# Moving the first cross attention's context keys and values into the linear attention of a two-layer decoder kernel

## The chip, the cores and the metric

The kernel runs on one core of a Trainium2 chip, in one launch. The metric is the device time of that launch in microseconds (us). The profiled execution also has a span, from the first to the last instruction that the profiler recorded; the time is a little longer than the span.

The engines run their own instruction streams and meet only at semaphores: TensorE (PE in the profile; its weight loads are PEld), VectorE (DVE), ScalarE (ACT), GpSimd (POOL) and SyncE (SP), which here only issues DMAs.

## The reference

x is 2 batches of 512 tokens with 128 features, the context is 2 batches of 32 tokens with 128 features. There are two layers of three sublayers, each added to its input and followed by a layer norm. The change is in the first two sublayers:

```python
# sublayer 0: linear attention with 16 heads of 8 features ("flow" form)
q, k = sigmoid(q), sigmoid(k)                       # v stays as it is
sink_incoming   = 1 / sum((q + EPS) * (k.sum(2) + EPS), -1)
source_outgoing = 1 / sum((k + EPS) * (q.sum(2) + EPS), -1)
conserved_sink, conserved_source = ...              # the same sums with k, q weighted
source_competition = softmax(clip(conserved_source, -1, 1)) * n
kv  = einsum('bhnd,bhnm->bhdm', k, v * source_competition[..., None])
out = einsum('bhnd,bhdm->bhnm', q * sink_incoming[..., None], kv) * sigmoid(conserved_sink)[..., None]
x = layernorm(x + out @ proj_w.T + proj_b)

# sublayer 1: cross attention of x to the context, 16 heads
q = x @ Wq.T + bq
k = ctx @ Wk.T + bk        # does not depend on x
v = ctx @ Wv.T + bv        # does not depend on x
x = layernorm(x + softmax(q k^T / sqrt(8)) v @ Wo.T + bo)
```

Behind them come an 8-bit feed-forward net, and in the second layer causal attention, a cross attention of the same kind (with keys and values of its own from the same context), and a ternary feed-forward net. The change does not touch these.

## The kernel before

Everything fits on the chip; weights and inputs are loaded at the start. The order of the work is written out by hand: there is one instruction stream for each engine, and `sem(name)` with `wait_ge` is the only thing that orders one engine against another. So an engine does exactly what its stream says next, and a wait holds all that stands behind it on that engine. Both batches (b = 0, 1) of 512 tokens (4 tiles of 128) are worked through with one batch on PE while another engine has the other. PSUM has 8 banks of 512 columns, named by hand: `bank(n)`, `ps[:, n, ...]`.

**The linear attention** on PE: projections (`gates`, `values`), transposes (`by_token`), then small products with a moving side of 16 columns (`denominators`, `weighted_sums`, L1234; `conserved`, L1245), then `key_values(0)`, `conserved(1, 0)`, `key_values(1)` (L1251, L1252, 128 columns), `linear_out(0)`, `linear_out(1)` (L1257), and the output projection (`attention_tail`, L1076, L1086). DVE works between these: `con_clipped` (L861), the weighting of the values (L868, L869, `vcomp_ready`), `kvm` and `fa` (L874 to L880), `ATT` (L883).

**The context's keys and values** of both cross attentions (n = 0 is the first, n = 1 the second) are made behind `attention_tail(0)`: two matmuls of 64 columns into bank 7 (L1294, `xk_psum`) and four of 128 columns into bank 6 (L1298, `xv_psum`). ACT copies the keys to `xk` with their bias (L621) and the values of n = 1 to `vrow` (L624). The values of n = 0 stay in bank 6 until DVE adds their bias.

**The block forms.** A cross attention multiplies the queries by a block matrix of keys, so DVE spreads them: `block_keys(n)` writes `KB` (L813, two instructions, `kb_ready`), `block_values(n)` writes `vrow` for n = 0 (L822) and `VB` (L826, two instructions, `vb_ready`). For n = 0 both are called behind the first layer norm and behind `int8_scales` of the two weights of the feed-forward net (L790 to L793).

**The layer norm** behind a sublayer: DVE takes the statistics, POOL the power -0.5 (L443), ACT applies it to batch 0 (L539, `ln_applied0`), DVE to batch 1 (L738, `ln_applied1`).

**The first cross attention** on PE starts with `keep_warm` (L1092: matmuls of 512 columns of the identity, whose result nobody reads), then:

```python
keep_warm(bank(3), 14)
transpose_x(l, 0)
keep_warm(bank(3), 3)
queries(l, n, 0)
keep_warm(bank(3), 2)
pe.wait_ge(sem("kb_ready"), n + 1)
pe.wait_ge(sem("vb_ready"), B * (n + 1))
pe.wait_ge(sem("masks_ready"), n + 1)
pe.wait_ge(sem("rep_ready"), 1)
transpose_x(l, 1)
scores(0)
queries(l, n, 1)
keep_warm(bank(7), 2)
scores(1)
```

`transpose_x` is L1104, `queries` L1067, `scores` L1118 with the masks of L1121. `transpose_x(1, 1)` also waits for `ln_applied1`. Behind the scores DVE takes each head's maximum (L755, `xneg`) and splits it (L764, L765, `NS`); PE transposes `NS` (L1128). `masks_ready` and `rep_ready` come from POOL (L436, L424). POOL's stream behind the first layer norm is: integers of the two int8 weights (L460, L464), copies (L473 to L478), the second mask (L483, L484), the ternary integers once their scales are there (`ternary_scales`, in the cross attention), and only then the second layer norm.

## Time and profile before

| | us |
|---|---|
| time, three executions | 285.08, 282.31, 285.00 (median 285.0) |
| the profiled execution: time | 281.84 |
| the profiled execution: span | 280.0 |
| PE busy in the span | 195.4 (70%) |
| DVE busy in the span | 172.9 (62%) |
| ACT busy in the span | 118.9 (42%) |
| POOL busy in the span | 82.4 (29%) |
| mean granted TensorE clock, of full speed | 0.807 |

The rows and the sum below are of the profiled execution, which is the fastest of the four: it lies 3.2 us under the median of the three. Busy shares are means over a span whose stages have different limits; what counts for a change is which engine waits for which at its place.

### The profile page before, as it was taken

The page shows a single profiled execution, that of the slowest core. Times are in us where ns is not written, and L with a number is a line of the kernel's source. Part 1 is how long each engine was busy: PE and PEld are TensorE (multiplying, and loading weights), DVE is VectorE, ACT ScalarE, POOL GpSimd, SP SyncE. Part 2 cuts the span into 40 slices and gives each one's busy share as a digit, 9 for nine tenths or more (in the row PEclk, how much of TensorE's full clock was granted, in tenths as well). Part 3 has the DMA queues.
Part 4 walks back from the last instruction along what each step waited for, and adds up shares of the span by engine and source line. Part 5 has one row for each costly group of instructions (what it writes and reads, how often), then busy time and mean ns, then how long its engine had stood idle before and what let it go on. Part 6 is the DMA issues. An engine that isn't in the chain of part 4 may idle for free.

```text
span 280.0 us, 4799 instructions
## 1 busy us (share of the span) xinstructions
PE 195.4 (70%) x1908; PEld 120.7 (43%) x1908; DVE 172.9 (62%) x428; ACT 118.9 (42%) x184; POOL 82.4 (29%) x124
## 2 busy tenths in 40 slices
PE   8899996788845055833788888897777998224560
PEld 3699982544631042511334444443354636111340
DVE  0523368473669896566966877871128534889894
ACT  3711024044256503520157766778753261217652
POOL 8134017952620456901322122122004100410002
PEclk9975599599965655885569999999999999857555
DMA  6990000000000000689690000000000000000002
GB/s 190 380 214 21 0 4 0 0 2 2 0 0 1 1 0 4 225 145 226 184 125 1 3 4 4 4 1 3 4 2 0 2 2 0 0 0 0 2 1 75
DMA packets 12246, 12.84 MB, mean 46 GB/s; under 512 B 1552, under 2 KB 11280, under 8 KB 12224
## 3 DMA queue, kind: packets, MB, share of 16 engines
q1 hardware_dynamic: 11712, 12.44, 18.4%
q8 instruction: 15, 0.25, 0.4%
q0 software_dynamic: 512, 0.10, 0.2%
q14 instruction: 7, 0.06, 0.1%
HBM read 8.77 MB, written 3.67 MB: 44 GB/s over the span
## 4 chain that ended last, share of the span: by engine, by line
PE 40%; DVE 33%; DMA 7%; POOL 6%; ACT 6%; issue 5%; SPq 2%; POOLq 0%; DVEq 0%; ACTq 0%
PE ps L1440 7%; DMA KU<-bounceK 3%; DVE stats L724 3%; PE ps L1418 2%; PE ps L1245 2%; DVE negm L977 2%; PE ps L1118 2%; POOL rstd L443 2%; DMA K<-in_consts 2%; DVE negm L980 2%; DMA QS<-NSTA 2%; PE ps L1234 2%; DVE hmax L919 2%; DVE X L738 2%; ACT X L539 2%
## 5 line engine op out<-in xcount | busy, mean ns | idle before, releaser
L443 POOL TENSOR_TENSOR rstd<-varp,half 128x4 f32<-128x4 f32 x12 | 12.2, 1020 | 89.9 <-DVE varp L732 89.9
L671 ACT ACTIVATE HH<-ps 128x1024 f32<-128x1024 f32 x20 | 20.4, 1023 | 15.1 <-PE ps L1374 15.1
L1389 PE MATMUL ps<-KU,QS 48*128 48x512 bf16 (+3 forms) x128 | 17.8, 346 | 10.8 <-DMA KU<-bounceK 9.1
L975 DVE TENSOR_REDUCE negm<-ps 128x2 f32<-128x1024 f32 x16 | 19.2, 1218 | 9.4 <-PE ps L1374 9.4
L671 ACT ACTIVATE KU<-ps 128x1024 f32<-128x1024 f32 x20 | 20.2, 1027 | 9.6 <-PE ps L1374 9.6
L1374 PE MATMUL ps<-cornerB,pickrowsB 64*128 64x128 bf16 (+1 forms) x320 | 22.4, 220 | 0.0
L1418 PE MATMUL ps<-QS,KU 51*128 51x512 bf16 (+3 forms) x128 | 15.9, 311 | 7.0 <-DVE negm L980 4.5
L539 ACT ACTIVATE X<-RES,nbias,rstd 128x128 f32<-128x128 f32 x24 | 9.9, 481 | 25.0 <-POOL nbias L446 25.0
L527 POOL DMA_DIRECT2D QS<-NSTA x16 | 9.3, 582 | 33.7 <-ACT NSTA L666 33.7
L1374 PEld LDWEIGHTS ps<-cornerB,pickrowsB 64*128 64x128 bf16 x320 | 15.7, 104 | 8.0 <-issue 2.5
L1092 PE MATMUL ps<-identB 128*128 128x512 bf16 x64 | 16.4, 379 | 0.0
L977 DVE TENSOR_REDUCE negm<-ps 128x2 f32<-128x768 f32 x16 | 15.3, 954 | 1.8 <-PE ps L1374 1.5
L1104 PE MATMUL ps<-K,X 128*128 128x128 f32 x32 | 6.8, 352 | 13.5 <-ACT X L539 9.1
L1440 PE MATMUL ps<-HH,VA 128*32 128x512 f32 (+3 forms) x128 | 13.9, 465 | 2.8 <-ACT KU L671 2.0
L989 DVE RECIPROCAL rz<-ps 128x16 f32<-128x16 f32 x8 | 2.1, 258 | 20.5 <-PE ps L1451 20.5
L755 DVE TENSOR_REDUCE xneg<-ps 128x64 f32<-128x2048 f32 x4 | 9.2, 2292 | 8.5 <-PE ps L1121 8.5
L1440 PE MATMUL ps<-KU,VA 128*32 128x256 f32 (+3 forms) x128 | 13.0, 442 | 1.6 <-ACT KU L671 1.6
L1389 PEld LDWEIGHTS ps<-KU,QS 48*128 48x128 bf16 x128 | 4.7, 98 | 19.0 <-issue 13.8
L738 DVE TENSOR_SCALAR X<-RES,mv,rstd 128x128 f32<-128x128 f32 x24 | 9.5, 457 | 4.5 <-POOL rstd L443 4.5
L452 POOL TENSOR_TENSOR XB<-X,R 128x512 f32<-128x512 f32 x8 | 10.1, 1265 | 5.6 <-DVE X L738 5.6
L1104 PEld LDWEIGHTS ps<-K,X 128*128 128x128 f32 x32 | 4.5, 174 | 16.0 <-ACT X L539 10.6
L724 DVE BATCH_NORM_STATS2 stats<-RES 128x6 f32<-128x128 f32 x48 | 10.5, 280 | 0.4
(243 smaller groups left out, 477.9 us busy)
## 6 DMA issues: line engine op xcount, KB each, us to landing
QS<-bounceQ SPq DMA_DIRECT2D x4, 288.0 KB, 6.1
KU<-bounceK SPq DMA_DIRECT2D x4, 288.0 KB, 7.6
K<-in_consts SPq DMA_DIRECT2D x1, 836.0 KB, 12.5
W<-in_wT SPq DMA_DIRECT2D x1, 832.0 KB, 8.5
bounceQ<-scratch SPq DMA_DIRECT2D x2, 384.0 KB, 5.8
bounceK<-scratch SPq DMA_DIRECT2D x2, 384.0 KB, 6.1
R<-in_rows SPq DMA_DIRECT2D x1, 704.0 KB, 9.4
XTQ<-in_xT SPq DMA_DIRECT2D x1, 512.0 KB, 3.4
```

The lines of the kernel that those rows point to most:

```text
L443: power = nc.gpsimd.tensor_tensor(rstd[:, sl], varp[:, sl], half[:, sl], ALU.pow)
L539: last = nc.scalar.activation(X[(l + 1) % 2][:, t, :], RES[:, t, :], ACT.Identity, bias=nbias[:, t:t + 1], scale=rstd[:, t:t + 1])
L671: nc.scalar.activation(probabilities(m), banks(place2(m)).rearrange("p a b -> p (a b)"), ACT.Exp, scale=SCALE).then_inc(sem("aexp_ready"), 1)
L724: last = nc.vector.bn_stats(stats[:, t, :], RES[:, t, :])
L738: last = nc.vector.tensor_scalar(X[(l + 1) % 2][:, t, :], RES[:, t, :], mv[:, t, 0:1], rstd[:, t:t + 1], ALU.subtract, ALU.mult)
L975: last = nc.vector.tensor_reduce(negm[:, t0 + 3, h:h + 2], s, AX.X, ALU.max, negate=True)
L977: nc.vector.tensor_reduce(negm[:, t0 + 2, h:h + 2], s[:, :, 0:3 * P], AX.X, ALU.max, negate=True)
L1092: mm(split(dst, P), identB[:, :], identB[:, :].unsqueeze(1).to_broadcast([P, 4, P]), start=True, stop=True)
L1374: last = mm(o[:, :, HALF * a:HALF * (a + 1)], pickrowsB[half, 2 * which + a, :], cornerB[half, 2 * which + a, :].unsqueeze(1).to_broadcast ...
L1389: mm(s[:, u, at:at + P * (i + 1)], QS[rows, pair, tile(t0 + i)], KS[rows, pair, t0 * P:(t0 + i + 1) * P], start=at == 0, stop=False, skip_ ...
L1418: mm(s[:, u, at:at + P * (TB - i)], KS[rows, pair, tile(t0 + i)], QS[rows, pair, (t0 + i) * P:(t0 + TB) * P], start=at == 0, stop=False, s ...
L1440: last = mm(bank(6)[EW * j:EW * (j + 1), i * P:S], VA[:, b * TB + i, g * QUAD % H + j, :], p[:, c:c + P * (TB - i)], start=(i == 0), stop= ...
```

## The change

`context_values(0)` (the two value matmuls of n = 0) and `context_keys()` (the two key matmuls, for n = 0 and 1) now stand between `conserved(0, 0)` and `key_values(0)` on PE; `context_values(1)` stays behind `attention_tail(0)`. They write the same banks 6 and 7, at columns beside what DVE has read by then (`con_clipped`). On DVE `block_keys(0)` and `block_values(0)` now stand between the weighting of the values and `kvm`. ACT copies the keys behind `comp` and ahead of `fa`. Since banks 6 and 7 are needed again, `linear_out(b)` waits for the readers of the context's results: `vb_ready` 1 for b = 0, `xk_ready` 2 for b = 1.

```diff
@@ ScalarE @@
                 nc.scalar.activation(comp[:, b, :], con_in[:, b, :], ACT.Exp, bias=eps1[:, 0:1]).then_inc(sem("comp_ready"), 1)
+            act.wait_ge(sem("xk_psum"), 2)
+            for n in range(2):
+                nc.scalar.activation(xk[:, n, :], ps[:, 7, n * 64:n * 64 + 64], ACT.Identity,
+                                     bias=C[:, 3:4] if n == 0 else 0.0).then_inc(sem("xk_ready"), 1)
...
-            for n in range(2):
-                act.wait_ge(sem("xk_psum"), 2)
-                nc.scalar.activation(xk[:, n, :], ps[:, 7, n * 64:n * 64 + 64], ACT.Identity,
-                                     bias=C[:, 3:4] if n == 0 else 0.0).then_inc(sem("xk_ready"), 1)
             act.wait_ge(sem("xv_psum"), 2 * B)
-            nc.scalar.copy(vrow[:, 1, :, :], split(ps[:, 6, B * D:2 * B * D], D)).then_inc(sem("xv_saved"), 1)
+            nc.scalar.copy(vrow[:, 1, :, :], split(ps[:, 6, D:(B + 1) * D], D)).then_inc(sem("xv_saved"), 1)
@@ VectorE @@
-                    dve.wait_ge(sem("xv_saved"), 1)
-                    step(nc.vector.tensor_tensor(vrow[:, 0, :, :], split(ps[:, 6, 0:B * D], D),
+                    dve.wait_ge(sem("xv_psum"), B)
+                    step(nc.vector.tensor_tensor(vrow[:, 0, :, :], split(ps[:, 6, D:(B + 1) * D], D),
...
                 nc.vector.tensor_tensor(v, v, heads(comp[:, b, :]), ALU.mult).then_inc(sem("vcomp_ready"), 1)
+            block_keys(0)
+            block_values(0)
...
-            block_keys(0)
-            block_values(0)
             cross(1, 0)
@@ TensorE @@
+            def context_keys():
+                pe.wait_ge(sem("con_clipped"), B)
+                for n in range(2):
+                    mm(ps[:, 7, n * 64:n * 64 + 64], w(f"xk{n}"), CT[:, :], start=True, stop=True).then_inc(sem("xk_psum"), 1)
+
+            def context_values(n):
+                if n == 0:
+                    pe.wait_ge(sem("con_clipped"), 1)
+                    pe.wait_ge(sem("w_loaded"), 16)
+                    pe.wait_ge(sem("ctx_loaded"), 16)
+                    pe.wait_ge(sem("ctxrep_ready"), 1)
+                for b in range(B):
+                    mm(ps[:, 6, tile(1 + b)], CR[:, b, :, :].rearrange("p a k -> p (a k)"), w(f"xv{n}"),
+                       start=True, stop=True).then_inc(sem("xv_psum"), 1)
+
             def linear_out(b):
+                pe.wait_ge(sem(("vb_ready", "xk_ready")[b]), b + 1)
                 pe.wait_ge(sem("kvm_ready"), b + 1)
...
             pe.wait_ge(sem("ones_set"), 1)
+            context_values(0)
+            context_keys()
             pe.wait_ge(sem("v_biased"), B)
             key_values(0)
...
             attention_tail(0)
-            pe.wait_ge(sem("ctx_loaded"), 16)
-            for n in range(2):
-                mm(ps[:, 7, n * 64:n * 64 + 64], w(f"xk{n}"), CT[:, :], start=True, stop=True).then_inc(sem("xk_psum"), 1)
-            pe.wait_ge(sem("ctxrep_ready"), 1)
-            for n in range(2):
-                for b in range(B):
-                    mm(ps[:, 6, tile(2 * n + b)], CR[:, b, :, :].rearrange("p a k -> p (a k)"), w(f"xv{n}"),
-                       start=True, stop=True).then_inc(sem("xv_psum"), 1)
...
+            context_values(1)
```

PE in the linear attention, before: `conserved` (L1245), `key_values` (L1251, L1252), `linear_out` (L1257), the output projection, then all of the context's matmuls (L1294, L1298) ahead of the first `keep_warm` (L1092).

```order
L1245 MATMUL ps<-wcon,scratch 128x16 x8
L1251 MATMUL ps<-HH 128x128 x4
L1252 MATMUL ps<-compsum,ones 128x16
L1245 MATMUL ps<-wcon,scratch 128x16 x4
L1251 MATMUL ps<-HH 128x128 x4
L1252 MATMUL ps<-compsum,ones 128x16
L1257 MATMUL ps<-kvm,XTQ 128x128 x8
L1076 MATMUL ps<-K,ATT 128x128 x8
L1086 MATMUL ps<-W,ATTT 128x128 x8
L1294 MATMUL ps<-CT,W 128x64 x2
L1298 MATMUL ps<-W,CR 128x128 x4
L1092 MATMUL ps<-identB 128x512 x14
```

The same stretch of PE in the changed kernel, where L1266 makes the values, L1257 the keys and L1273 is `linear_out`.

```order
L1245 MATMUL ps<-wcon,scratch 128x16 x8
L1266 MATMUL ps<-W,CR 128x128 x2
L1257 MATMUL ps<-CT,W 128x64 x2
L1251 MATMUL ps<-HH 128x128 x4
L1252 MATMUL ps<-compsum,ones 128x16
L1245 MATMUL ps<-wcon,scratch 128x16 x4
L1251 MATMUL ps<-HH 128x128 x4
L1252 MATMUL ps<-compsum,ones 128x16
L1273 MATMUL ps<-kvm,XTQ 128x128 x8
L1076 MATMUL ps<-K,ATT 128x128 x8
L1086 MATMUL ps<-W,ATTT 128x128 x8
L1266 MATMUL ps<-W,CR 128x128 x2
```

Four matmuls of six have moved ahead of `key_values(0)`.

DVE between the first layer norm and the first maxima of the cross attention, before.

```order
L738 TENSOR_SCALAR X<-RES,mv,rstd 128x128 x4
L790 TENSOR_REDUCE wam<-KU 128x4
L792 TENSOR_SCALAR ws<-wam 128x4
L793 RECIPROCAL winv<-ws 128x4
L790 TENSOR_REDUCE wam<-KU 128x1
L792 TENSOR_SCALAR ws<-wam 128x1
L793 RECIPROCAL winv<-ws 128x1
L813 TENSOR_TENSOR KB<-K,xk 128x128 x2
L822 TENSOR_TENSOR vrow<-ps,R 128x256
L826 TENSOR_TENSOR VB<-vrow,K 128x128 x2
L755 TENSOR_REDUCE xneg<-ps 128x4x4x4
```

In the changed kernel L793 is followed by L755 there, and the five instructions of L813 to L826 stand in the linear attention, behind the weighting of the values (L869).

```order
L869 TENSOR_TENSOR HH<-HH,comp 128x512
L813 TENSOR_TENSOR KB<-K,xk 128x128 x2
L822 TENSOR_TENSOR vrow<-ps,R 128x256
L826 TENSOR_TENSOR VB<-vrow,K 128x128 x2
L876 SCALAR_TENSOR_TENSOR kvm<-ps,K 128x128
```

`kvm`, which `linear_out` needs, now comes behind them.

## Rows read from the trace of the kernel before

**Rows 1.** Engine PE's waits in the first 82 us: total, times, longest.
```profile
PE ps L1104 <- issue: 3.7, 1, 3.7
```
**Rows 2.** Timeline around that wait: start us, us, engine, line [idle before, releaser].
```profile
45.32 1.13 PE L1067 MATMUL ps<-XTQ,W 128*128 128x512 f32 x2
...
45.80 0.33 DVE L738 TENSOR_SCALAR X<-RES,mv,rstd 128x128 f32<-128x128 f32 x1
...
46.28 0.59 PE L1092 MATMUL ps<-identB 128*128 128x512 bf16 x2
...
48.51 0.16 DVE L793 RECIPROCAL winv<-ws 128x1 f32<-128x1 f32 x1
48.59 0.64 DVE L813 TENSOR_TENSOR KB<-K,xk 128x128 f32<-128x128 f32 x2
...
49.59 0.84 DVE L826 TENSOR_TENSOR VB<-vrow,K 128x128 f32<-128x128 f32 x2
...
50.54 1.08 PE L1104 MATMUL ps<-K,X 128*128 128x128 f32 x4 [3.66 <-issue]
```
**Rows 3.** The chain that ended last, both batches' scores: start us, us, what.
```profile
54.39 1.75 PE ps L1067 x2
...
56.91 0.50 PE ps L1118 x8
...
58.47 0.33 PE ps L1128 x4
```
**Rows 4.** Windows: stretch, busy us of each engine, granted clock, DMA share, GB/s.
```profile
10.00:18.00 8.00, 8.00 (x74) 7.93 (x73) 2.88 (x9) 4.30 (x8) 0.53 (x2) 1.00 1.06 298
...
19.00:35.00 16.00, 16.00 (x76) 16.00 (x76) 5.14 (x17) 1.32 (x4) 4.81 (x5) 0.50 0.16 41
...
35.00:36.00 1.00, 1.00 (x10) 0.94 (x8) 0.69 (x1) 0.00 (x0) 0.00 (x0) 0.87 0.00 0
...
49.00:55.00 6.00, 4.46 (x53) 3.54 (x54) 1.90 (x6) 0.59 (x1) 5.66 (x8) 0.50 0.00 0
...
56.00:79.00 23.00, 17.75 (x232) 10.88 (x230) 13.49 (x39) 9.03 (x15) 11.26 (x11) 1.00 0.01 1
```
**Rows 5.** The chain in the linear attention: start us, us, what.
```profile
27.14 1.89 PE ps L1251 x8
...
29.27 1.71 PE ps L1245 x8
...
33.11 2.98 PE ps L1257 x16
```
**Rows 6.** Timeline: weighting of the values, the context's matmuls, the first transposes.
```profile
26.54 0.68 DVE L869 TENSOR_TENSOR HH<-HH,comp 128x512 f32<-128x512 f32 x1
...
35.14 0.69 DVE L883 TENSOR_TENSOR ATT<-ps,fa 128x512 f32<-128x512 f32 x1 [0.66 <-PE ps L1257]
...
39.65 1.11 PE L1298 MATMUL ps<-W,CR 128*128 128x128 f32 x8
...
43.99 0.66 PE L1104 MATMUL ps<-K,X 128*128 128x128 f32 x4 [0.21 <-ACT X L539]
```
**Rows 7.** Timeline, POOL's copies that the moved steps read; the load before them.
```profile
12.25 0.53 POOL L420 COPY CR<-CT 128x128 f32<-128x128 f32 x2 [3.19 <-DMA CT<-in_ctxT]
...
18.32 0.30 POOL L423 CAST pickX<-K 128x128 bf16<-128x128 f32 x1 [5.53 <-DMA K<-in_consts]
```
**Rows 8.** Durations (ns, min/median/max) of DVE's splitting of the maxima and block values.
```profile
L765 DVE SCALAR_TENSOR_TENSOR NS<-xneg,NS x2: 224/224/224, 57.1 to 61.1; 128x64 bf16<-128x64 f32 x2
...
L826 DVE TENSOR_TENSOR VB<-vrow,K x4: 279/284/644, 49.6 to 121.1; 128x128 f32<-128x128 f32 x4
```
**Rows 9.** POOL's timeline during the cross attention.
```profile
51.87 1.49 POOL L464 TENSOR_SCALAR KU<-KU 128x512 bf16<-128x512 f32 x1
...
55.18 3.65 POOL L483 TENSOR_SCALAR KU<-KU 128x1024 f32<-128x1024 int32 x1
...
68.02 0.70 POOL L460 TENSOR_SCALAR KU<-KU,winv 128x512 f32<-128x512 f32 x1 [8.09 <-DVE winv L806]
```

More of the change, by code:

```diff
@@ L1288, in _ @@
             linear_out(1)
-            pe.wait_ge(sem("w_loaded"), 16)
             attention_tail(0)
-            pe.wait_ge(sem("ctx_loaded"), 16)
-            for n in range(2):
-                mm(ps[:, 7, n * 64:n * 64 + 64], w(f"xk{n}"), CT[:, :], start=True, stop=True).then_inc(sem("xk_psum"), 1)
-            pe.wait_ge(sem("ctxrep_ready"), 1)
-            for n in range(2):
-                for b in range(B):
-                    mm(ps[:, 6, tile(2 * n + b)], CR[:, b, :, :].rearrange("p a k -> p (a k)"), w(f"xv{n}"),
-                       start=True, stop=True).then_inc(sem("xv_psum"), 1)
+            context_values(1)
             pe.wait_ge(sem("identB_ready"), 1)
```

## The prediction, made before the changed kernel was run

> **What bounds the kernel now.** I read the waits of PE first. In the first 82 us its longest is the one ahead of L1104, 3.7 us [rows 1]. The timeline around it shows which it is [rows 2]: PE has done the first queries (L1067) and two filling matmuls by 46.28 + 0.59 = 46.87 and starts the transposes of batch 1 at 50.54. `ln_applied1`, on which these also wait, came at 45.80 + 0.33 = 46.13, so it is not that. The profile writes "issue" for the releaser, but the code has only `kb_ready`, `vb_ready`, `masks_ready` and `rep_ready` there, and DVE's second L826 ends at 49.59 + 0.84 = 50.43, just before PE starts. So PE waits for `block_values(0)`. The chain that ended last goes through the same place, and after it goes on through PE (L1104, L1118, L1067, the second L1118) [rows 3]: PE bounds this stretch, and whatever is taken from it here arrives at the end unless another engine is late.
>
> Then I read the windows for the granted clock. PE runs at 1.2 GHz (0.50) from 19 to 35.3 us and again from 49 to 55.6 us, and at 2.4 GHz between and after, up to 79 us [rows 4]. The second stretch begins 2 us into the wait. The first is odd: PE was never idle ahead of it (8.00 of 8.00 us), yet most of its work there were products of 16 columns. It ended while `linear_out` ran, after some 4 us of 128-column work with no small product between.
>
> **What is taken from the cross attention.** Four terms, all on PE and on the chain:
> - The wait itself: 3.66 us [rows 2]. With the change the waits ahead of L1104 are met when PE arrives.
> - The four transposes (L1104) took 1.08 us at 1.2 GHz; at 2.4 GHz the same four took 0.66 [rows 2, 6]: 0.42.
> - `scores(0)` went from 50.54 + 1.08 = 51.62 to 54.39, 2.77 us; `scores(1)` at 2.4 GHz from 56.91 to 58.47, 1.56 us [rows 3]: 1.21.
> - The queries of batch 1 took 1.75 us on the chain, those of batch 0 at 2.4 GHz 1.13 [rows 2, 3]: 0.62.
>
> The last three need the clock to stay up. Without the wait PE has no idle time of over 1 us from 36 us on, and I take it that it does. Sum: 5.91 us.
>
> What is late next? DVE must have ended `int8_scales` before it can take the maxima: at 48.51 + 0.16 = 48.67 [rows 2], while PE would end `scores(0)` at 46.87 + 0.66 + 1.56 = 49.1 (both shifted alike by what follows). PE is still later, by 0.4 us. DVE's first maxima (2.3 us) and their splitting (0.4) end 2.8 us behind `scores(0)`, PE's queries, ACT's copy (0.7) and `scores(1)` 3.5 us behind it: PE is later again, by 0.7. POOL ends the second mask at 59.9 and then idles 8.09 us until the ternary scales at 68.02 [rows 9]; these come 5 us earlier, POOL's own work 1 us later, which leaves it 2 us of idle time. Nobody else takes over.
>
> **What is added to the linear attention.** PE is on the chain without a gap there [rows 5], so each added matmul counts. Moved in are two value matmuls and two key matmuls. The profile shows an fp32 matmul as two records, so these are 8. At 1.2 GHz 8 records of 128 columns (L1251) take 1.89 us, 8 of 16 columns (L1245) 1.71 [rows 5]: nearly the same, the loading of the 128 weights sets it, so the keys with 64 columns lie between. 4 x 0.236 + 4 x 0.22 = 1.8 us. At 2.4 GHz 8 such records took 1.11 us in the old place (L1298) [rows 6], and that is the lower bound. But the clock rises at 35.3 us [rows 4] in the middle of `linear_out` (it starts at 33.11 and takes 2.98 [rows 5]). If it rises at the same time, 1.8 us of work are pushed behind the rise, where they take half: **+0.9 us**. That is the value that I take; the bounds are in the rivals.
>
> The waits of the moved PE steps cost nothing: DMA had brought the context at 12.25 and the last constants at 18.32 [rows 7], the other weights and rows were issued between them on the same queue, and `con_clipped` 2 is done when L869 runs (26.54 [rows 6]). The removal of the two key matmuls and of two value matmuls behind the output projection gives nothing, for `keep_warm` (L1092) fills the time up to the layer norm. It ends some 1 us before `ln_applied0` now, where it was 0.21 us [rows 6].
>
> DVE: KB can start when ACT has copied the keys, about 0.4 us behind the key matmuls at 27.14 + 1.8 = 28.9. The five instructions took 48.59 to 50.43 = 1.84 us [rows 2], so they end at 31.2. Queued behind them is `kvm(0)`, whose product took 27.14 to 29.27 [rows 5] and now ends at 28.9 + 2.1 = 31.1. `linear_out(0)` waits for it (and, new, for `vb_ready` 1), but PE is at `key_values(1)` until 34.9: 3 us of cover. Before, DVE had ended `fa(1)` at 35.14 - 0.66 = 34.48 [rows 6], 1.37 us behind the product of `key_values(1)` (PE at 33.11); now that is 34.9 + 1.4 = 36.3, while `linear_out(0)` ends at about 36.1. The cover is exceeded by 0.2 us, which batch 1 (PE until 36.09 + 0.9 = 37.0) hides. ACT's two key copies (0.5 us) stand ahead of `fa`, whose result DVE wants at 31.5.
>
> **Sum:** 0.9 - 5.9 = -5.0 us. On the profiled execution's own time: 281.84 - 5.0 = 276.8 us. On the median: 285.0 - 5.0 = 280.0. The four executions of before (mean 283.6) differ by up to 3.2 us without any edit, presumably because the clock falls and rises at other places, and the changed kernel will have such a spread of its own. 283.6 - 5.0 = 278.6; since I compare with the median I take **279.0**. No change can be told from one of under about 1% (2.9 us).
>
> **A rule against it.** DVE's splitting of the first maxima (L764, L765) moves from 56.8 to about 52 us, where POOL is in L464 and L460 instead of L483 [rows 9]. L765 took 224 ns both beside L483 and at 61.1 with POOL idle; L826 took up to 644 ns beside L464, against 279 elsewhere [rows 8]. So L765 can cost between 0 and the 1.5 us of L464, of which 0.7 is covered: 0 to +0.8. I take 0, since L765's own row shows no effect. The Trainium skill ("SBUF — State Buffer", Who interferes with whom) says that a VectorE instruction with two SBUF inputs contends with a GpSimd instruction that reads SBUF, and whoever comes second is blocked for the whole instruction. L826's row agrees, L765's beside L483 does not; by the rule the sum would be -4.2.
>
> **Rivals.**
> - *Early clock.* The added matmuls make the 128-column work ahead of `conserved(1, 0)` longer (3.9 us of weights-bound work in a row, where it was 2.1), and the clock comes up there or in `key_values(1)`. Then about 3.5 us more of PE's work go at double speed: 1.8 us less, 277.2. For it: `linear_out` was reached after such a row of work. Against it: nothing shows that 3.9 us do.
> - *Late clock.* The small products now lie 1.8 us nearer to the rise. If it comes only behind the output projection, the whole 1.8 us count, the 0.8 us saved in `linear_out` are lost, and what stands behind it doubles, some 1.7 us (four transposes as L1104's 0.66, eight records as L1298's 1.11 [rows 6]): +4.3 instead of +0.9, 282.4. That is inside 1% of the median.
> - *The wait was not `vb_ready`.* If PE was held by something else at 46.87 (the profile only says "issue"), the wait stays and 0.9 to 1.8 us are added: 286. Against it is the end of L826 0.11 us before PE's start, and that POOL's work for `masks_ready` and `rep_ready` stands ahead of all it does here.
> - *Slower: a slow cross attention.* If the longer idle time ahead of the first transposes (1 us in place of 0.21) lets the clock fall there, the cross attention, which ran at 2.4 GHz, is dearer: PE was busy for 17.75 us from 56 to 79 us [rows 4]; I put 11 of them on the chain (the rest is filling and covered work), and they double: 279 + 11 = 290. It decides if the clock is at 0.50 when `scores(0)` begins and stays there through the weighing. Against it: the fall at 49 us came with PE idle for 3.66 us, the one at 18 us with the small products, and `keep_warm` stands on both sides of this gap.
>
> **How the numbers follow.** Forecast (with a contention of 0 to 0.8 in it) 0.60; early clock 0.15; late clock 0.15; the wait stays 0.04; slow cross attention 0.06. Range: the forecast has the spread of the executions around it, 279.0 - 2 to + 2; early clock reaches 275.5, late clock 283. So 275.5 to 283.0 holds the first three less their tails. Faster by over 1% (below 282.1): nearly all of the forecast, early clock, and a third of late clock: 0.78. Within 1%: 0.15. Slower by over 1%: 0.07.
>
> **What the profile would show.** No wait of PE of over 1 us between 36 and 60 us; L1104 of batch 1 starts at about 47.8 and takes 0.66; the first maxima (L755) start at about 50.1, not 54.51, the second at about 53.5, not 58.51; `ATT` (L885) starts at about 36.3, not 35.14; the four moved matmuls take 1.8 us; clock 1.00 from 36 to 70 us; L765 at 224 ns. I would be wrong if `scores(0)` starts late for another wait, or if the clock's stretches lie otherwise later in the program, which is worth 2 to 3 us either way.

## The result, and the profile after

The changed kernel took 279.60, 273.39, 274.01 and 273.47 us: median 273.74, against 283.65 us of before (281.72 to 285.08). The ratio is 0.965 with an interval of 0.956 to 0.974, so 3.5% or 9.9 us faster. That lies below the forecast range of 275.5 to 283.0. A ratio that is given with an interval, here and below, compares only those executions of either kernel that lie within 1.5% of its shortest; medians and means are of all executions. The profile shown here is of the execution of 279.60 us, the longest of the four: its rows hold 2.2 us of the gain (281.84 to 279.60), and the rest is looked for in the experiments.

The wait is gone. PE's waits in the first 82 us of the changed kernel, to be held against [rows 1]:

```profile
PE ps L1104 <- ACT X L539: 4.4, 2, 3.3
PE ps L1165 <- DVE xz L778: 1.4, 1, 1.4
...
PE ps L1128 <- DVE NS L765: 0.7, 1, 0.7
```

The columns are the total in us, the number of waits and the longest. The 3.7 us of "issue" have left the list. Two waits for the layer norms (1.15 and 3.3 us) remain, of which the first was 0.21 us before, and the one for `NS` has grown from 0.3 to 0.7 us. The timeline at the place of [rows 2]:

```profile
49.20 0.59 PE L1092 MATMUL ps<-identB 128*128 128x512 bf16 x2
...
49.63 0.60 PE L1104 MATMUL ps<-K,X 128*128 128x128 f32 x4
...
50.16 0.50 PE L1118 MATMUL ps<-KB,XTQ 32*128 32x128 f32 x8
...
51.76 0.16 DVE L793 RECIPROCAL winv<-ws 128x1 f32<-128x1 f32 x1
51.84 2.29 DVE L755 TENSOR_REDUCE xneg<-ps 128x64 f32<-128x2048 f32 x1
```

The transposes of batch 1 follow the filling without a pause and take 0.60 us, not 1.08; the scores take 1.5, not 2.8. DVE is ready (51.92) just as the scores are: the 0.4 us by which it was to be early are used up. The first maxima (L755) start at 51.84, not at the 50.1 of the prediction, since all of this stands later by what the linear attention lost in this execution. The linear attention, for [rows 5] and the DVE rows of [rows 6]:

```profile
28.39 1.20 PE L1266 MATMUL ps<-W,CR 128*128 128x128 f32 x4
...
29.38 0.95 PE L1257 MATMUL ps<-CT,W 128*128 128x64 f32 x4
...
30.12 2.02 PE L1251 MATMUL ps<-HH 128*128 128x128 f32 x8
...
36.06 2.85 PE L1273 MATMUL ps<-kvm,XTQ 128*128 128x128 f32 x16
...
38.15 0.69 DVE L885 TENSOR_TENSOR ATT<-ps,fa 128x512 f32<-128x512 f32 x1 [0.56 <-PE ps L1273]
```

The four matmuls took 28.39 to 30.12 = 1.73 us, forecast 1.8. `ATT` starts 3.0 us later than before. Only part of that is the change's, for PE is 1.4 us late already where the new work begins (28.39; before, `key_values(0)` began at 26.98). The windows say why, against [rows 4] (columns as there, the granted clock third from the end):

```profile
10.00:17.00 7.00, 7.00 (x63) 6.75 (x61) 2.63 (x7) 4.30 (x8) 0.53 (x2) 1.00 1.05 305
17.00:18.00 1.00, 1.00 (x8) 1.00 (x8) 0.17 (x1) 0.00 (x0) 0.00 (x0) 0.65 1.11 172
19.00:37.00 18.00, 18.00 (x86) 18.00 (x86) 6.47 (x22) 1.64 (x6) 4.81 (x5) 0.50 0.18 47
37.00:38.00 1.00, 1.00 (x8) 1.00 (x7) 0.56 (x2) 0.00 (x0) 0.00 (x0) 0.61 0.00 0
38.00:75.00 37.00, 31.02 (x347) 19.47 (x345) 25.64 (x71) 13.36 (x23) 23.12 (x26) 1.00 0.01 2
```

In this execution the clock fell at 17.3 us, not 18.2, in the part of the program that both kernels share, and came back at 37.8, not 35.3. From there to 75 us it stayed at 2.4 GHz, as forecast.

### The profile page after: what moved, and what is told of

Its sections match the earlier page's. It is cut to its first block, busy times and chain, and to the rows that moved or that the text cites. A ratio compares the mean times of both kernels' runs of the same rounds, so it can differ in the third digit from the quotient of the medians.

```text
span 277.8 us, 4800 instructions
## 1 busy us (share of the span) xinstructions
PE 197.2 (71%) x1906; PEld 123.2 (44%) x1908; DVE 173.4 (62%) x428; ACT 119.0 (43%) x184; POOL 82.1 (30%) x124
## 4 chain that ended last, share of the span: by engine, by line
PE 43%; DVE 32%; POOL 6%; ACT 6%; DMA 5%; issue 4%; SPq 1%; POOLq 0%; another core or an unknown queue 0%; DVEq 0%; ACTq 0%
PE ps L1448 7%; DMA KU<-bounceK 3%; PE ps L1426 2%; PE ps L1245 2%; ACT X L539 2%; DVE negm L977 2%; POOL rstd L443 2%; DVE stats L724 2%; DVE negm L980 2%; PE ps L1234 2%; DMA QS<-NSTA 2%; PE ps L1118 2%; DVE hmax L919 2%; PE ps L1459 2%; DVE negm L975 2%
## 5 line engine op out<-in xcount | busy, mean ns | idle before, releaser
L443 POOL TENSOR_TENSOR rstd<-varp,half 128x4 f32<-128x4 f32 x12 | 12.2, 1019 | 93.1 <-DVE varp L732 93.1
L1397 PE MATMUL ps<-KU,QS 48*128 48x512 bf16 (+3 forms) x128 | 18.6, 359 | 9.7 <-DMA KU<-bounceK 8.4
L1426 PE MATMUL ps<-QS,KU 51*128 51x512 bf16 (+3 forms) x128 | 16.2, 316 | 6.9 <-DVE negm L980 4.2
L1092 PE MATMUL ps<-identB 128*128 128x512 bf16 x64 | 16.4, 379 | 0.0
L1397 PEld LDWEIGHTS ps<-KU,QS 48*128 48x128 bf16 x128 | 4.8, 101 | 17.9 <-issue 13.1
L755 DVE TENSOR_REDUCE xneg<-ps 128x64 f32<-128x2048 f32 x4 | 9.2, 2292 | 3.4 <-PE ps L1121 3.4
L980 DVE TENSOR_REDUCE negm<-ps 128x4 f32<-128x1024 f32 x8 | 9.7, 1216 | 2.0 <-PE ps L1382 2.0
```

The costliest lines, as they stand in the source:

```text
L443: power = nc.gpsimd.tensor_tensor(rstd[:, sl], varp[:, sl], half[:, sl], ALU.pow)
L980: last = nc.vector.tensor_reduce(negm[:, t0 + 1, h:h + QUAD].rearrange("p (r u) -> p u r", u=2), s.rearrange("p u (r k) -> p u r k", r=2), ...
L1092: mm(split(dst, P), identB[:, :], identB[:, :].unsqueeze(1).to_broadcast([P, 4, P]), start=True, stop=True)
L1397: mm(s[:, u, at:at + P * (i + 1)], QS[rows, pair, tile(t0 + i)], KS[rows, pair, t0 * P:(t0 + i + 1) * P], start=at == 0, stop=False, skip_ ...
L1426: mm(s[:, u, at:at + P * (TB - i)], KS[rows, pair, tile(t0 + i)], QS[rows, pair, (t0 + i) * P:(t0 + TB) * P], start=at == 0, stop=False, s ...
```

## The experiments

All runs can be read with one cut. I take the start of the first layer norm's power (L443 on POOL) as the milestone between the linear attention and the rest. The start of the second layer norm's power, behind the first cross attention, is the next one. These rows in the kernel before, then in the kernel after:

```profile
40.95 1.02 POOL L443 TENSOR_TENSOR rstd<-varp,half 128x4 f32<-128x4 f32 x1 [16.88 <-DVE varp L732]
...
76.40 1.04 POOL L443 TENSOR_TENSOR rstd<-varp,half 128x4 f32<-128x4 f32 x1 [2.35 <-DVE varp L732]
```
```profile
43.87 1.02 POOL L443 TENSOR_TENSOR rstd<-varp,half 128x4 f32<-128x4 f32 x1 [19.65 <-DVE varp L732]
...
73.23 1.04 POOL L443 TENSOR_TENSOR rstd<-varp,half 128x4 f32<-128x4 f32 x1 [2.35 <-DVE varp L732]
```

### The two kernels again

No edit: the changed kernel, and the kernel before.

> The changed kernel once more, for a profile of an undisturbed execution and a ratio with more runs behind it. Theory A (the clock rises earlier in the linear attention, because the added matmuls make a denser row of 128-column work): clock at 1.00 before 33 us, the first cross attention's first maxima (L755) at or before 48 us, ratio about 0.965. Theory B (the linear attention pays about 1 us as forecast, and the rest of the gain comes behind 75 us, where the clock's stretches lie otherwise): L755 at about 50 us, and the distance from it to the end shorter than before's 225.5 us by about 5 us.

> The kernel before against itself: ratio 1.00, for the spread of its executions (281.7 to 285.1 so far) and a second profile. If the spread comes from where the clock falls and rises, this profile shows stretches at 0.50 that start elsewhere than at 18.5, 49 and 79.8 us.

The changed kernel took 273.27 to 279.35 us (median of six 275.07), ratio 0.973 (0.966 to 0.981). Before against itself: 0.999 (0.994 to 1.004), but its executions lie between 278.2 and 284.5 us, and in its profile the clock fell at 17.4, rose at 37.9 and fell again at 51.6 us, where it was 18.2, 35.3 and 48.9 in the first one. In the changed kernel's second profile (279.02 us) the first maxima (L755) start at 51.51 us, 225.7 us ahead of the span's end, where before it was 225.5: so neither theory has what it expected there, no early clock in this profile and no gain behind the first maxima. A third profile of the changed kernel, meant for a short execution, came out at 278.92 us.

> The changed kernel once more, one look, for a profile of an execution near 273.5 us. Expected there if the linear attention makes the difference: the clock falls after 17.8 us or rises before 35.5 us, and the first cross attention stands 2 to 3 us earlier than in the profile of the execution of 279.6 us. If later stretches make it: the same place there, and a clock that rises earlier than 143 us in the causal attention.

All executions together: before, 88 of them (the profiled one of 281.84 us not counted), 278.1 to 285.3 us, mean 282.2. The change, 11 of them, 273.3 to 279.6 us, mean 275.9, six of them below 274.1. The mean gain is 6.3 us, give or take 1.7 (twice the standard error, 0.84 us, of the 11). The 9.9 us of the first comparison were three short executions of four.

### Where the time lies in each profile

For every profile the time of the execution, the milestone, the stretch from it to the second norm's power (the first cross attention), and all that is left of the time behind the milestone, in us:

| kernel | time | milestone | to the second norm | behind the milestone |
|---|---|---|---|---|
| before | 281.84 | 40.95 | 35.45 | 240.9 |
| before again | 284.50 | 42.96 | 35.72 | 241.5 |
| before, matmuls added | 281.06 | 40.86 | 35.45 | 240.2 |
| before, longer row | 283.12 | 42.67 | 35.63 | 240.5 |
| before, two fillers | 274.94 | 35.35 | 34.66 | 239.6 |
| block forms late | 281.97 | 43.77 | 32.30 | 238.2 |
| change | 279.60 | 43.87 | 29.36 | 235.7 |
| change again | 279.02 | 43.54 | 29.34 | 235.5 |
| change, third profile | 278.92 | 43.50 | 29.35 | 235.4 |
| change, one filler | 278.68 | 43.39 | 29.36 | 235.3 |
| change, two fillers | 282.21 | 46.87 | 29.36 | 235.3 |
| change, more fillers | 281.63 | 46.23 | 29.36 | 235.4 |
| change, mask first | 274.49 | 38.49 | 29.85 | 236.0 |
| change, longer row | 273.36 | 38.34 | 29.33 | 235.0 |
| change, longer row, fillers | 270.95 | 36.06 | 29.28 | 234.9 |

This settles the greater part. Behind the milestone the first four rows have 240.8 us in the mean (240.2 to 241.5) and the three of the change 235.5 (235.4 to 235.7): **-5.2 us**. In the first cross attention alone it is 29.35 against 35.56: **-6.2 us**, and 1 us of it is lost again further behind. Nearly all the rest of the spread lies ahead of the milestone, 35 to 47 us.

### The context's matmuls alone

In the kernel before, between `conserved(0, 0)` and `key_values(0)`:

```diff
+            pe.wait_ge(sem("con_clipped"), B)
...
+            for b in range(B):
+                mm(ps[:, 6, tile(1 + b)], CR[:, b, :, :].rearrange("p a k -> p (a k)"), w("xv0"), start=True, stop=True)
+            for n in range(2):
+                mm(ps[:, 7, n * 64:n * 64 + 64], w(f"xk{n}"), CT[:, :], start=True, stop=True)
```

> The kernel before with the four moved matmuls added in the new place as well, with nobody reading them (two of 128 columns into bank 6, two of 64 into bank 7, between conserved(0, 0) and key_values(0)); all else as before. Theory A: not slower than before, perhaps faster by 1 to 3 us, since the clock rises earlier. Theory B: slower by 0.9 to 1.8 us (ratio 1.003 to 1.006).

12 executions, 278.1 to 286.6 us, mean 283.2, ratio 0.995 (0.987 to 1.003). In the mean it is 1.0 us slower than the kernel before, which is theory B's sign and size; the ratio of the shorter executions would as well fit theory A's "not slower". The spread does not let one decide. In its profile the clock rose at 35.2 us, so not earlier than in the kernel before.

### The block forms late

```diff
-            block_keys(0)
-            block_values(0)
...
+            nc.vector.tensor_tensor(vrow[:, 0, :, :], split(ps[:, 6, D:(B + 1) * D], D),
+                                    row("xbv").unsqueeze(1).to_broadcast([P, B, D]), ALU.add).then_inc(sem("vrow0_ready"), 1)
...
             int8_scales("w2n", False, FC)
+            block_keys(0)
+            block_values(0)
             cross(1, 0)
```

`linear_out(0)` and `block_values(0)` wait for `vrow0_ready`.

> The changed kernel with the context's matmuls, the key copies and the addition of the value bias (L822) in the new place, but KB (L813) and VB (L826) back behind int8_scales, so PE waits for them again ahead of the transposes of batch 1. Forecast's theory: the wait is back, less L822's 0.4 us: 3.3 us of waiting, the clock falls in it, time 0.5 to 1.5 us above before. Theory A: the linear attention's share of the gain stays, 2 to 4 us faster than before. If block_values was never what PE waited for, it is as fast as the changed kernel.

Median 282.0 us, mean 281.5, within 1 us of before's; the shorter executions alone give 0.985 (0.979 to 0.992). Neither theory's time came. The wait in it:

```profile
PE ps L1104 <- DVE KB L813: 2.9, 1, 2.9
```

The wait is back and is now put down to DVE by name, 2.9 us where 3.3 were expected. So it was the block forms that PE waited for. But the clock did not fall in this profile:

```profile
38.00:78.00 40.00, 31.10 (x346) 19.28 (x344) 26.15 (x76) 13.41 (x23) 23.32 (x26) 1.00 0.01 1
```

The first cross attention is 32.30 us long, 2.95 us more than the change's and 3.26 less than before's. The forecast's two kinds of terms thus come apart: 2.95 us for the wait (its length here 2.9), 3.26 us for the clock (forecast 0.42 + 1.21 + 0.62 = 2.25) and the 0.8 us by which this wait is shorter than the old one of 3.66, 3.0 together.

### Filling the linear attention

```diff
             denominators(1)
+            pe.wait_ge(sem("identB_ready"), 1)
+            keep_warm(bank(5), 2)
             weighted_sums(0, 0)
+            keep_warm(bank(5), 2)
             weighted_sums(0, 1)
             values(1)
             conserved(0, 1)
+            pe.wait_ge(sem("v_biased"), 1)
+            keep_warm(bank(4), 2)
             weighted_sums(1, 0)
...
```

And so on ahead of each group of small products, in eight places; one matmul in place of two in the first run, and four more places, with the denominators, in the last.

> The changed kernel with eight filling matmuls (512 columns of the identity, read by nobody) in the linear attention, one ahead of each group of small products and one ahead of the context's matmuls. They cost 8 x 0.22 = 1.8 us at 2.4 GHz, twice that at 1.2. Theory C (the clock falls at 17 to 18 us because the 16-column products count as little work): with enough filling the clock stays at 1.00 and the stretch from 18 to 37 us, whose PE work is nearly all at half speed, shrinks by 6 to 8 us net. If one each is not enough it falls as before and the time rises by 2 to 3.6 us. Rival D (the busy share is what counts, and something else made it fall): no effect on the fall, time up by 2 to 3.6 us.

> The same with two filling matmuls at each of the eight places: 3.5 us at 2.4 GHz. Theory C: the clock stays up where one was too little, time 4 to 6 us below the changed kernel; and since the clock's fall then no longer depends on when an execution starts, its executions spread less than the changed kernel's 273.3 to 279.6 us. Rival D: 4 to 7 us slower than the changed kernel.

> The kernel before with the same sixteen filling matmuls. With the clock held up in the linear attention in both, the difference from the run with two fillers in the changed kernel is the change alone: the forecast's terms give -5.9 us in the cross attention and +1.1 us for the moved matmuls at 2.4 GHz, so 4.8 us. If the change's extra gain of 3 to 5 us came from the clock's rise in the linear attention, it must be absent here; if it came from elsewhere, the difference is 8 to 10 us.

> The changed kernel with two filling matmuls in 12 places: the eight of the run with two fillers and one ahead of each of the four groups of denominators, so that the filling begins at 10 us and not at 15.6. If the fall at 17 us comes of the little work of the products ahead of it, this keeps the clock up in all executions: 271 to 272 us in nearly all, with 1 us of filling more than before; if the phase decides regardless, the same two clusters as with two fillers (271 and 280 to 282).

Executions, in us: one filler 272.4, 278.7, 278.7, 278.9; two fillers 271.1, 271.6, 279.7, 282.2; before with two fillers 274.9, 275.0, 275.2, 287.1; more fillers 272.6, 272.7, 273.0, 273.7, 281.5, 281.6. The profile of the kernel before with two fillers (274.9 us) is one with the clock up in the linear attention. Its windows:

```profile
10.00:28.00 18.00, 18.00 (x154) 16.62 (x153) 7.94 (x23) 4.92 (x11) 6.02 (x9) 1.00 0.68 175
28.00:38.00 10.00, 9.44 (x68) 7.13 (x67) 6.67 (x27) 3.24 (x9) 1.83 (x3) 1.00 0.01 2
...
45.00:46.00 1.00, 1.00 (x20) 0.83 (x20) 0.00 (x0) 0.39 (x1) 0.90 (x2) 0.92 0.00 0
46.00:49.00 3.00, 3.00 (x45) 2.16 (x38) 0.80 (x1) 0.20 (x1) 2.85 (x5) 0.50 0.00 0
```

The stretch from 18 to 35 us at 1.2 GHz is gone, and the milestone stands at 35.35 us with 3.5 us of filling in it. So filling can keep the clock up here, and without the fall the kernel before is 5.6 to 7.6 us earlier at the milestone (35.35 against 40.95 and 42.96), filling included. But in all the filled kernels a part of the executions is long, and the three profiles of such executions show the fall (one filler: 16.9 us; two: 17.1, milestone at 46.87; more: 19.5); they pay for the fillers at half speed. With 12 places two of six are still long, where the fall was to be gone if the little work ahead of it were its whole cause. Theory C holds in part: filling makes the fall rarer, it does not exclude it, and what decides in the single execution is open.

The shortest of each, with two fillers in both: 274.9 before, 271.1 with the change, -3.8 us where -4.8 were expected. That is not 8 to 10: in these short executions, three and two, the gain beyond the forecast is absent, as it must be if it comes from the clock in the linear attention and not from elsewhere. (In the filled profile of before the stretch at 1.2 GHz in the cross attention is also shorter, 45.8 to 49.2 us, and the cross attention with it, 34.66 us.)

### Moving the start

```diff
+            nc.gpsimd.memset(RES[:, :, :].rearrange("p t d -> p (t d)")[:, 0:380], 0.0).then_inc(sem("delayed"), 1)
...
+            sp.wait_ge(sem("delayed"), 1)
             sp.dma_start(XT[0][:, :], xT).then_inc(sem("xT_loaded"), 16)
...
-            for _ in range(10):
+            for _ in range(12):
                 mm(bank(7), warm[:, 0:P], warm[:, :], start=True, stop=True)
```

The other two runs fill more columns and have 14 and 16 of these warming matmuls.

> The changed kernel with its whole start put off by about 0.85 us (the first DMA waits for a fill of 380 columns on GpSimd; two more warming matmuls on TensorE bridge it). Theory E (the places at which the clock can change lie at fixed distances of time, not at fixed instructions, and the profiled executions lie in a narrow band against them, falling at 16.6 to 17.3 us): the fall comes at about the same time on the profile's clock, so one piece of work earlier in the program, and the time differs from 279 + 0.85 us. Rival F (fall and rise are tied to the instructions): all stretches move by 0.85 us and the times are 274.2 and 280 us.

> The same with 1.7 us (1380 columns, four more warming matmuls). [...] Rival F: 275.1 and 281 us, stretches moved by 1.7 us.

> The same with 2.55 us (2370 columns, six more warming matmuls). Theory E: again another band; between them the three delays must show both kinds of execution in their profiles. Rival F: 276 and 282 us, stretches moved by 2.55 us.

Times less the delay: 273.7 to 277.4, 273.2 to 278.4 and 273.3 to 278.4 us. The falls in the profiles came at 18.2, 19.6 and 19.4 us, less the delay 17.4, 17.9 and 16.9; the rises less the delay at 34.5, 35.0 and 37.3. Less the delay the falls lie where those of the undelayed profiles lie (16.2 to 19.0), which is as F has it, but that range is as wide as the delays; the rises varied. Neither theory is shown. What the three add is the part behind the milestone: 235.3, 235.6 and 234.5 us, again about the change's value. 12 executions that only started later have the same mean less the delay, 276.1 us, as the change (275.9).

### The two kernels cut behind the first norm

All loads and the linear attention, then the first norm's result is stored; everything behind it is left out, so these times are of that stretch alone.

```diff
             ln_apply(0)
+            return
             cross(1, 0)
```

(the same on every engine, SyncE storing the norm's result)

> The kernel before, ended behind the first layer norm: all loads and the linear attention with its context matmuls as before, then the first norm's result is stored and nothing of the rest is computed. So its time is that of the loads and the linear attention alone, as often as it is run. In the ten full profiles so far the path from the first norm's statistics to the end took 240 to 241.5 us in kernels of the old order, so the full kernel's 278.2 to 284.8 us would put this stretch's spread into the linear attention. Expected: times spread over 5 to 6 us, some 46 to 52 us, evenly.

> The changed kernel, ended in the same place in the same way. Theory G (the added matmuls make the clock rise earlier in those executions whose phase allows it): about half of its executions lie at the low end of the range of the cut kernel before, or below it, others 1 us above its high end; mean 1 to 2 us below it. Theory B (the linear attention pays for the moved matmuls and the extra gain is made elsewhere): every execution 0.9 to 1.8 us later, mean 1 to 1.8 us above it.

| | executions, us |
|---|---|
| before, cut | 49.56, 49.84, 50.02, 52.09, 52.14, 52.30, 53.16, 53.43 |
| change, cut | 47.99, 48.59, 50.83, 53.51, 53.82, 54.94 |

The medians are alike (52.1 and 52.2) and so are the means (51.6 both), but the spread is not: the change's long ones are 1.5 us longer, its short ones 1.5 us shorter. Theory B has the long ones, G the short ones, and neither has the mean. The short ones are two executions against three, which is little.

### A profile of a short execution, and POOL's order

```diff
             ln_pool(0)
+            pool.wait_ge(sem("masks_ready"), 1)
+            step(nc.gpsimd.tensor_scalar(mf[:, :], mraw1[:, :], 0.0, -1e20, ALU.is_equal, ALU.mult))
+            nc.gpsimd.tensor_copy(MB[:, 1, :], mf[:, :]).then_inc(sem("masks_ready"), 1)
             for n, g, scales in ((0, "w1n", FC), (FC, "w2n", 1)):
```

In the listing above these three lines are removed from their old place behind the copies.

> The changed kernel with GpSimd's second mask (L483, L484) ahead of the integers of the int8 weights. In the changed kernel's profile L765 takes 600 and 350 ns beside L464, L460 and L478, where it took 224 before beside L483. If VectorE waits there for GpSimd's reads, L765 beside L483 takes 224 ns again and PE's wait ahead of L1128 (0.7 us) shrinks by 0.3 to 0.4 us; if the length has another cause it stays at 350 to 600 ns. In the time this is too small to see.

274.49 and 274.40 us. This is the first profile of a short execution of the changed kernel's order on PE. Its linear attention:

```profile
25.21 1.20 PE L1266 MATMUL ps<-W,CR 128*128 128x128 f32 x4
26.21 0.95 PE L1257 MATMUL ps<-CT,W 128*128 128x64 f32 x4
26.95 2.02 PE L1251 MATMUL ps<-HH 128*128 128x128 f32 x8
...
29.05 1.15 PE L1245 MATMUL ps<-wcon,scratch 128*128 128x16 f32 x8
30.05 1.14 PE L1251 MATMUL ps<-HH 128*128 128x128 f32 x8
```

The windows name the moment:

```profile
19.00:29.00 10.00, 10.00 (x49) 10.00 (x49) 3.56 (x13) 1.33 (x5) 2.47 (x4) 0.50 0.13 38
29.00:30.00 1.00, 1.00 (x10) 1.00 (x9) 0.68 (x4) 0.00 (x0) 0.00 (x0) 0.86 0.00 0
30.00:39.00 9.00, 8.60 (x65) 7.04 (x65) 5.59 (x19) 1.86 (x4) 0.51 (x1) 1.00 0.01 2
```

The clock rose at 29.3 us, right behind the row of L1266, L1257 and L1251, and the second L1251 took 1.14 us instead of 2.02. The kernel before with the matmuls added has the same work on PE and began this row at 25.18 us too; in its profile the clock rose at 35.2, and the milestone stands at 40.86, here at 38.49. So the early rise is worth **2.4 us** against that kernel, and 2.2 against the execution of 279.6 us (13.3 in place of 15.5 us from L1266 to the milestone). The other 3.2 us between these two executions (28.39 against 25.21 at L1266) lie ahead of the changed code: in the short one the first small products (L1224) began 0.8 us earlier (9.78 against 10.62) and the clock fell at 19.0, not 17.3.

As to L765, the run did not test what it was meant to, for L765 of batch 0 came beside the cast and that of batch 1 beside L464. Its rows and POOL's (L471 and L472 are the second mask here, L483 and L484 elsewhere):

```profile
49.18 1.09 DVE L765 SCALAR_TENSOR_TENSOR NS<-xneg,NS 128x64 bf16<-128x64 f32 x1
...
52.74 0.23 DVE L765 SCALAR_TENSOR_TENSOR NS<-xneg,NS 128x64 bf16<-128x64 f32 x1
```
```profile
45.43 3.67 POOL L471 TENSOR_SCALAR KU<-KU 128x1024 f32<-128x1024 int32 x1
49.16 1.04 POOL L472 CAST MB<-KU 128x1024 bf16<-128x1024 f32 x1
...
51.68 1.51 POOL L464 TENSOR_SCALAR KU<-KU 128x512 bf16<-128x512 f32 x1
```

The first started 0.02 us behind POOL's cast and ended 0.07 us behind it: 1.09 us for 0.22 us of work. The second ran in the midst of L464 in 0.23 us. PE's wait ahead of L1128 shrank by 0.1 us only, and the cross attention became 0.5 us longer (29.85 in place of 29.35): in this profile GpSimd's new order cost more than it brought.

### A longer row

```diff
             key_values(0)
-            conserved(1, 0)
             key_values(1)
+            conserved(1, 0)
```

> The changed kernel with key_values(1) ahead of conserved(1, 0), so that on TensorE the context's matmuls and both key_values stand in one row of 128-column (and 64-column) work, 6 us long at 1.2 GHz where it was 3.9. [...] Rival (the row is nothing to the clock, the phase alone decides): two clusters at 273.4 and 279.3 as in the changed kernel.

> The kernel before with key_values(1) ahead of conserved(1, 0): a row of 4.3 us of 128-column work, with no context matmul moved. Theory G: this row does for the kernel before what the moved matmuls do for the changed one: part of its executions 3 to 5 us faster (274.5 to 277 us), median 2 to 4 us below before. Rival: no effect, ratio 1.00.

> The changed kernel with the longer row and with two filling matmuls at each of seven places ahead of it (the eighth, behind key_values(0), is left out). [...] If it is the fastest version, its mean lies at 273 us or below.

In the changed kernel: 273.4, 274.7, 276.4, 277.2, 277.4, 277.7 us. None of 279 us is among these six, the highest is 1.7 us below. But the short ones are fewer too: the median is 276.8 and the mean 276.1, where the changed kernel's eleven executions have 274.0 and 275.9, so the order gains nothing. In the profile (273.36 us) the clock rose at 28.8 us:

```profile
28.74 0.33 PE L1252 MATMUL ps<-compsum,ones 128*128 128x16 f32 x2
28.92 1.14 PE L1251 MATMUL ps<-HH 128*128 128x128 f32 x8
```

In the kernel before the same reordering did nothing: median 282.1, mean 281.9 of 12, ratio 0.997 (0.991 to 1.003); in its profile the clock rose at 37.3 us. Its row without the context's matmuls is 4.3 us long, and I had expected 2 to 4 us from it. So theory G is not shown: in this kernel a row of 4.3 us brought nothing, while an early rise was seen in one profile with the changed kernel's row of 3.9 us and in one with the longer form of 6. What tells these apart I cannot say from the runs, and the rival that the row is nothing to the clock stands.

With the fillers: 270.9, 271.0, 271.1, 271.2, 281.6, 281.7 us. The median of 271.2 is the lowest of the study, 0.966 of before (0.959 to 0.974), but the mean, 274.6, is only 1.3 us under the changed kernel's and above the 273 expected, since two of six are as long (281.6 and 281.7) as the longest with two fillers (282.2): the longer row did not help them. The windows of the execution of 270.95 us:

```profile
10.00:28.00 18.00, 18.00 (x156) 16.91 (x155) 8.16 (x27) 5.13 (x13) 5.98 (x9) 1.00 0.60 174
28.00:38.00 10.00, 9.46 (x66) 6.93 (x65) 7.20 (x27) 2.46 (x6) 1.22 (x2) 1.00 0.01 2
```

It never left 2.4 GHz in the linear attention. Its milestone stands at 36.06 us, that of the kernel before with two fillers at 35.35 with two filling matmuls more (2 x 0.22): +1.1 us, what eight such records take at 2.4 GHz (1.11 [rows 6]).

## Why the prediction was wrong, point by point

- **The wait and who causes it** (3.66 us): right. It is gone in the change, and back as 2.9 us for DVE's block forms when these alone are put back.
- **The clock stays up in the cross attention** (0.42 + 1.21 + 0.62): right in the change's rows (1.00 from 38 to 75 us; 0.60 for the transposes, 1.5 for the scores). The wait as the cause of the fall is shown only in part: the clock fell in or just behind the wait of 3.66 us in all five profiles of the old order, and in no full profile of the change did it fall in this stretch, but it stayed up through 2.9 us of waiting in the run with the block forms late.
- **The sum behind the norm** (-5.9): -6.2 in the cross attention itself (29.35 against 35.56 us), so the terms held, with 0.3 us more than forecast. A loss is in it that I had set at 0: in the profile after, L764 and L765 of batch 1 took 0.46 and 0.35 us for 0.20 and 0.22, and the PE step behind them (L1128) stands 2.97 us ahead of its old place where the maxima (L755) stood 3.36 ahead. Up to the end the gain is -5.2. The missing 1 us is lost where the change touches nothing and the forecast had no term: about 0.2 in the 8-bit feed-forward net (28.54 to 28.56 us to the next norm's power in place of 28.24 to 28.54) and 0.7 in the causal attention (108.1 to 108.5 in place of 107.1 to 107.9). There the transfer into `QS` took 5.53 to 5.59 us on the chain of the three profiles of the change and 5.22 and 5.26 in two of before, which is a part of it; why is open. Also open is why the second power of the first norm (L443) comes 2.4 us behind the first in every profile with the block forms early and 2.04 us in all the others; the chain goes through the first, so it is not a part of the loss.
- **The moved matmuls** (+0.9, with 1.8 us of work): the work took 1.73 us. In the profiles whose clock rose at 36.7 to 37.9 us the milestone stands at 43.7 us with the change (43.87, 43.54, 43.50 and, cut, 43.86) and at 42.7 without (42.96, 42.67 and, cut, 42.34): +1.0. Right for these.
- **The failed step is the clock in the linear attention**: the +0.9 us taken from one place of its rise (35.3 us), and the rival "Early clock", with its price of 1.8 us and its chance of 0.15. In the one profile of a short execution with the changed order on PE (mask first) the rise came as the rival describes it, at 29.3 us, ahead of `key_values(1)`, and took 2.2 to 2.4 us off; against the forecast's +0.9 it turns the linear attention's share into a gain. Six of eleven executions of the change lie below 274.1 us, where 275.5 was to be the end of the range. The milestone of this profile (38.49) and those of 279 us (43.6) are 5 us apart. The rival had no more than 1.8 of it; 3.2 lie ahead of the changed code, since I worked with one place of the fall, 18.2 us, and it varies from 16.2 to 19.0 in the profiles without fillers or delay. The changed kernel itself was never profiled in a short execution, so that its own have the early rise is inferred: from their time, and from the two runs of nearly its order.
- **The spread** was seen and mis-sized with it: "the forecast has the spread of the executions around it, 279.0 - 2 to + 2". Four executions of before showed 3.2 us, 88 show 7.2. A median of three or four executions out of such a spread moves by several us: the first comparison gave -9.9, all executions together -6.3 ± 1.7, which still holds the forecast's -5.0. So of the 9.9 us, some 3.6 are the luck of three short executions in four. The ends of the two ranges also moved by about the forecast: the lowest from 278.1 to 273.3, the highest from 285.3 to 279.6. Less 240.8 and 235.5 us behind the milestone, the lowest ones would have it at 37.3 and at 37.8 (an estimate): the kernel before gets there as early without any matmul moved. None of its short executions was profiled, so whether its clock rises early in them too, and the moved matmuls have no part in it, is an untested rival. Whether the change brings more than its -5.2 + 0.9 in the mean, by being short more often than before, is made likely by six of 11 executions below 274.1 us against nine of 88 of before below 279.3 (5.2 more), and by the cut kernels' short ones, but not shown: the cut kernels' means are equal.
- **The rule against it** (VectorE and GpSimd): setting it at 0 because of one row was wrong, but the rule does not hold in every row either. The Trainium skill ("SBUF — State Buffer", Who interferes with whom) says that a VectorE instruction with two SBUF inputs contends with a GpSimd instruction that reads SBUF, and that the one that issues second is blocked until the first has finished. The trace agrees where L765 meets L460, L478 or the cast L484: it took 0.60, 0.35 and 1.09 us and ended 0.07 to 0.08 us behind the GpSimd instruction. It does not agree where L765 ran in the midst of L464 (mask first, batch 1: 0.23 us) or of L483 (0.22 to 0.23 us in before and in before with two fillers). Nor was L826 beside L464 a proof for the rule, as I had read it: its 644 ns ended at 50.23, and L464 went on to 50.99. Why GpSimd's instructions differ in this no run here shows.

## What to carry to other kernels

A wait that stands on the chain and is caused by work which needs none of the chain's data is worth moving: its length and what the slow clock behind it costs could be summed from rows to within 0.3 us in its own stretch, and to within 0.7 us up to the end. Before a time is forecast from one profile, look how much work that profile has at half clock and how far its place moves from execution to execution: here the change was worth 5 us and the place of the clock's fall and rise another 5 to 7, so the milestone that divides the profile told more than any median of four. A busy TensorE is not enough to keep its clock: here it fell among products with 16 columns without a pause ahead of it.

## What the runs showed of the hardware

- The clock fell to 1.2 GHz at 16.2 to 19.0 us in every profile without fillers (the delayed starts aside), with PE busy without a pause ahead of it (6.00 of 6.00 us from 10 to 16 in each). With matmuls of 512 columns between the products of 16 columns it stayed at 1.00 through the linear attention in two profiles and fell in three (16.9, 17.1 and 19.5 us).
- Once down in those without fillers, it rose at 28.8 to 29.3 us, at 35.2 or at 36.7 to 37.9 us, and not in step with the instructions: with the changed kernel's order on PE it rose at 29.3 (mask first) and at 37.1 to 37.8.
- A wait of 2.9 us did not bring the clock down in one profile; with one of 3.66 us it fell in all five, 2.0 to 2.7 us into the wait in four and 0.9 us behind its end in the fifth (fall at 45.8 us, wait over at 44.95).
- VectorE's L765, 0.22 us alone, took 1.09 us behind a GpSimd cast of 1.04 us and 0.60 us beside L460, but 0.22 to 0.23 us in the midst of L464 and L483, also on GpSimd.
